# A macaron layer on one core: scan window, replicated rows through DRAM, tile order and the start of job 0

## The chip, the cores and the metric

The kernel runs on one core of one Trainium2 chip. The metric is the device time of one execution in microseconds; times are medians over repeated runs. Five parts of the core matter: TensorE (PE, matrix products), VectorE (DVE), ScalarE (ACT, activations and copies), GpSimd (POOL, elementwise work on SBUF) and SyncE (SP), whose queue issues nearly all DMAs. Each works through its own instructions in program order and waits on semaphores for the others.

## What is computed

Three sublayers on x of 4 x 1024 tokens and 128 features: a mixture of experts at half weight, a state-space mixer, the mixture again.

```python
x = x + 0.5 * ffn(layernorm(x))
x = x + attn(layernorm(x))
x = x + 0.5 * ffn(layernorm(x))

# ffn: 64 experts of 88 inner rows, top 8 of 64 by sigmoid scores inside the best 4 of 8 groups
rw = route(x)                                        # tokens x experts, zero where not chosen
expert_out = silu(x @ Wg[e].T) * (x @ Wu[e].T) @ Wd[e].T
out = sum_e(expert_out * rw[:, e]) + mlp(x, Sg, Su, Sd)      # shared part: 176 rows, weight 1

# attn: D = 128 channels, N = 64 states
left, right = split(x @ W_up + b_up); x = silu(conv3(left))
delta = softplus(x @ W_delta + b_delta); Bm = x @ W_B + b_B; Cm = x @ W_C + b_C
h_t = exp(delta * A) * h_(t-1) + delta * Bm * x;  y_t = sum_n(h_t * Cm)
out = ((y + D_skip * x) * silu(right)) @ W_down + b_down
```

## The kernel before

**Blocks, jobs and tiles.** Tokens are cut into 8 blocks of 512. A job is one mixture sublayer on one block: 16 jobs, first the 8 of the first mixture, with those of the second set between and behind them as their blocks get through the mixer (`JOBS`). All experts' inner rows lie together: 5632 routed rows (44 tiles of 128) and 176 shared ones, 46 tiles in all. `SLOTS` is 736, one tile each, and every engine's main loop runs over them. For tile t, PE makes gate and up products in split fp16 (high weights by high and low x, low weights by high x: three products each, `gate_up`, recorded at L488 as all PE work), ACT makes silu (L758), DVE the product of both (L920, `prod`), POOL multiplies a routed tile by the rows of routing weights (L1049, `hidden`), and PE adds the down product into one bank, three slots later (`LAG`, `downs_at`). The second shared tile is merged: its 48 gate rows and 48 up rows share one tile, so it has no up products. In job 0, down products wait for the routing of that job and are made up later by a table.

**Weights.** They arrive as twelve quads of four tiles in the memory called `arena` and are split into fp16 highs (ACT, L764, `high_halves`) and lows (DVE, L955, `low_halves`), for later quads at the slots in `HIGHS` and `LOWS`.

**Preparing a job.** The steps MEAN, VAR (variance and logits), RSTD (logarithm and exponential on ACT, a Newton step on POOL), SCALE (rstd spread by PE, applied by DVE at L817), SPLIT (x into fp16 high, ACT L672, and low, POOL L1019), TANH, ROUTE (23 steps on DVE) and ROWS_OUT (weight rows by PE) are put into slots by a planner that works from fixed tables. Job 0 goes through the first of them ahead of slot 0. `product_at` looks for a slot that may take an extra product: inside the scans only the third slot of a macro of four, or the third or fourth of one of five.

**The mixer and the scans.** For each block a chain of steps (LN_MEAN to EXPS) gives delta (`m_sq`), delta times x (`m_cent`, called dx here) and B and C rows (`bc_sb`). One scan runs over the 512 tokens with 4 states of 32 channels on the 128 partitions. A macro is 4 of the 64 states for all 128 channels, so four scans, one for each group of 32 channels: PE spreads B (`spread`), DVE multiplies by dx (L939) and scans (L949), four times each, two at the start of its first slot and one each in its second and third, ACT makes the decays (L750), POOL multiplies by the C rows (L1060), PE adds up the channels (`add`). There are 16 macros to a block and 128 in all, laid over the slots from `FIRST_SLOT` 74 to `LAST_SLOT` 664, so each takes four or five slots.

**SP's queue.** delta and dx must stand in four copies, one for each group of 32 partitions. SP makes 16 copies of 32 x 512 for each (L439, L444) between SBUF tiles, from iteration 14 of the 16 of a block. C rows go to DRAM (L431) and come back, four DMAs for each macro (L455), two macros deep (`C_RING`); the first wait in each such load is for POOL's terms of two macros before. All in one queue, in this order:

```python
if k == 12: store_bc(n)
if k == 14: replicate(n)
load_c_rows(m + C_RING - 1)
```

Of the kernel before, what the change touches and what calls it, by code (L numbers as in the profile page):

```python
# [12 lines left out]
P = 128  # L13
# [16 lines left out]
TILES = -(-ROWS // P)  # L30
QUAD = 4
# [3 lines left out]
LOWS = {1: 1, 5: 2, 6: 3, **{QUAD * (c - 2): c for c in range(4, QUADS)}}  # L35
# [18 lines left out]
FIRST_SLOT, LAST_SLOT = 74, 664  # L54
# [16 lines left out]
EXTRA = {"first job": 11, "first block": 54, "first decays": 64, "last job": LAST_SLOT + 9}  # L71
GAPS = sorted([*range(16, 54, 5), *range(58, FIRST_SLOT, 4), *map(macro_start, range(MACROS))])
# [52 lines left out]
ROUTED = {0: 5}  # L125
for _slot, _part in enumerate(LAST_PARTS):
    put(PREPARE, _slot, 0, ROUTE, *_part, False)
put(PREPARE, ROUTED[0], 0, ROWS_OUT)
SPLITS, SCORED = {0: 0}, {0: 0}
for _j in range(1, NJOBS):  # L130
    _layer, _blk = JOBS[_j]
    _last = _j == NJOBS - 1
    if not _last:
        ROUTED[_j] = next(s for s in range(_j * TILES - 4, 0, -1) if s not in TAKEN and
                          IN_MACRO.get(s, (0, 2, 5))[1:] in ((2, 4), (2, 5)))
        TAKEN.add(put(PREPARE, ROUTED[_j], _j, ROWS_OUT))
    _at = max(SPLITS[_j - 1] + 3, ROUTED[_j - 1] - 10, 7, MIXED_AT[_blk] + 2 if _layer else 0)
# [3 lines left out]
    SCORED[_j] = put(PREPARE, _exp + 3, _j, TANH)  # L141
# [8 lines left out]
LN_MEAN, LN_VAR, LN_RSTD, LN_SPREAD, LEFT, RIGHT, TAP, CONV, CONV_X, DELTA, BC, EXPS = range(12)  # L150
for _n in range(NBLK):
    if _n == 0:
        _steps = {LN_MEAN: 50, LN_VAR: 52, LN_RSTD: EXTRA["first block"], LN_SPREAD: 56, LEFT: 58, RIGHT: 58, TAP: 58,
                  CONV: 59, CONV_X: 60, DELTA: 62, BC: 62, EXPS: EXTRA["first decays"]}
# [14 lines left out]
    for _s, _length in ((LN_SPREAD, 70), (CONV, 180), (BC, 76)):  # L169
        longer(_steps[_s], _length)  # L170
    for _s, _at in _steps.items():
        put(MIXER, _at, _n, _s)
# [33 lines left out]
for _j in range(1, NJOBS - 1):  # L206
    if _j == 1:
        _laid = [(18 + 4 * k, *_part) for k, _part in enumerate(LAST_PARTS)]
    elif _j == 2:
        _laid = [(SCORED[2] + 3 + 3 * k, *_part) for k, _part in enumerate(  # L210
# [5 lines left out]
    assert _laid[-1][0] < ROUTED[_j] < _j * TILES - 2  # L216

def downs_at(slot):
# [3 lines left out]
    if slot <= 11:  # L223
        return {6: (0,), 7: (1,), 8: (2, 3), 9: (4,), 10: (5, 6), 11: (7, 8)}.get(slot, ())
# [8 lines left out]
def routed_before(tile):  # L233
    j, i = divmod(tile, TILES)
    return j * ROUTED_TILES + min(i, ROUTED_TILES)

def macaron(nc, x_in, w_up, w_delta, w_bc, w_down, vecs_in, a_log, gate_wt, gate_bias,
            weights_in, wd_in, states_in, fold_in, eye_in, centre_in, out):
    ctx = ExitStack()  # L240
    with ctx:
# [12 lines left out]
        def part(at, k):  # L254
# [3 lines left out]
        rep = [[part(WAYS * (D_RING + U_RING), 2 * WAYS * n + k) for k in range(2 * WAYS)] for n in range(2)]  # L258
        c_row = [part(WAYS * (D_RING + U_RING + 4), k) for k in range(C_RING)]
# [42 lines left out]

        s_x = [sem(f"x_loaded{k}") for k in range(2)]
# [11 lines left out]
            "logits_stored", "tanh_ready", "score_ready", "rows_spread", "weight_rows"))  # L315
# [834 lines left out]
```

## Time and profile before

| | us |
|---|---|
| median of three runs | 2007.21 (2006.14 to 2010.03) |
| the profiled execution | 2010.34 |
| its span, first to last instruction | 2008.5 |
| first gate product of tile 0 | 18.2 |
| products of tiles 0 to 73, ahead of the scans | 21.0 to 198.8 |
| scan stage, products of tiles 74 to 663 | 206.9 to 1840.2 |
| tiles behind the scans | to 2002.4 |

The product of DVE at L920 is made once for each tile in order, so its start times tell at which tile the kernel stands. Engines' busy times say how full a stretch is, not who sets its pace: for that one looks at what ended each idle time. The granted TensorE clock is at its full 2.4 GHz in nearly all of the span; short stretches at 1.2 GHz stand in the head.

### The profile page before, as it was taken

The numbers are of one execution on the slowest core, as the hardware profiler recorded it, in microseconds if no ns is written. First come the engines' busy times: TensorE is split into PE (matmuls) and PEld (weight loads), VectorE is DVE, ScalarE is ACT, GpSimd is POOL, SyncE is SP. The second block draws the span as 40 slices with busy tenths as digits, with TensorE's granted clock in tenths as the row PEclk, the third lists the DMA queues.
The fourth block names the chain that finished last, engine by engine and source line by source line (L and its number), as shares of the span: only waits on it lengthen the run. The fifth ranks groups of instructions, "written<-read, shape, count | busy, mean of one in ns | idle before, by whom it ended". The sixth has DMA issues, their size and how long they took to land.

```text
span 2008.5 us, 25684 instructions
## 1 busy us (share of the span) xinstructions
PE 1916.1 (95%) x7888; PEld 816.3 (41%) x7888; DVE 1673.4 (83%) x2553; ACT 1241.0 (62%) x1867; POOL 1633.2 (81%) x1623
## 2 busy tenths in 40 slices
PE   7999899999999999999999999999999999999999
PEld 3444333444334443343434433444344334334444
DVE  4645898899999998899999999899998989997533
ACT  4435667666776676676766766666667666664322
POOL 3646788898888899888988999788898898988454
PEclk9999999999999999999999999999999999999999
DMA  6001110210020002100110012000200120010000
GB/s 244 0 1 35 40 22 22 60 31 19 22 61 27 21 22 56 40 22 16 45 50 22 22 33 57 27 22 22 67 23 16 32 64 27 22 32 6 1 6 6
DMA packets 43338, 68.46 MB, mean 34 GB/s; under 512 B 13632, under 2 KB 14400, under 8 KB 42816
## 3 DMA queue, kind: packets, MB, share of 16 engines
q1 hardware_dynamic: 43200, 66.82, 11.6%
q8 instruction: 62, 1.02, 0.2%
q14 instruction: 76, 0.62, 0.1%
HBM read 45.80 MB, written 4.19 MB: 25 GB/s over the span
## 4 chain that ended last, share of the span: by engine, by line
PE 40%; DVE 12%; issue 7%; POOL 5%; ACT 5%; SPq 3%; DMA 0%; DVEq 0%; ACTq 0%; POOLq 0%
PE bank L488 40%; DVE arena L949 3%; DVE bank L939 3%; POOL arena L1060 2%; DVE hid L920 2%; POOL hid L1049 2%; DVE route L836 2%; ACT arena L750 2%; SPq L444 2%; SPq L439 1%; ACT L783 1%; ACT silu_g L758 1%; SPq L455 0%; ACT L799 0%; DMA arena<-bc_rows 0%
## 5 line engine op out<-in xcount | busy, mean ns | idle before, releaser
L1049 POOL TENSOR_TENSOR hid<-hid,rw 128x512 f32<-128x512 f32 x704 | 895.8, 1285 | 167.6 <-DVE hid L920 127.1
L758 ACT ACTIVATE silu_g<-bank 128x512 f32<-128x512 f32 x736 | 426.7, 596 | 623.6 <-PE bank L488 620.5
L488 PE MATMUL bank<-hid,wd 128*128 128x512 f32 x1472 | 759.0, 599 | 15.6 <-DVE x L929 8.0
L1060 POOL TENSOR_TENSOR arena<-arena 128x512 f32<-128x512 f32 x512 | 653.1, 1277 | 114.5 <-DVE arena L949 41.6
L920 DVE SCALAR_TENSOR_TENSOR hid<-bank,silu_g 128x512 f32<-128x512 f32 x736 | 488.2, 680 | 253.5 <-PE bank L488 150.7
L488 PE MATMUL bank<-xh,wu_high 128*128 128x512 f16 x1440 | 431.0, 381 | 40.7 <-DVE hid L920 39.1
L488 PE MATMUL bank<-xh,wg_high 128*128 128x512 f16 x1472 | 442.0, 382 | 16.2 <-ACT silu_g L758 12.6
L939 DVE TENSOR_TENSOR bank<-bank,arena 128x512 f32<-128x512 f32 x512 | 354.7, 693 | 25.4 <-PE bank L488 19.1
L488 PEld LDWEIGHTS bank<-hid,wd 128*128 128x128 f32 x1472 | 271.5, 190 | 158.1 <-issue 53.3
L949 DVE TENSOR_TENSOR_SCAN arena<-arena,carry,bank 128x512 f32<-128x512 f32 x256 | 327.7, 1280 | 9.0
L750 ACT ACTIVATE arena<-arena,a_neg 128x512 f32<-128x512 f32 x512 | 327.4, 710 | 1.4
L949 DVE TENSOR_TENSOR_SCAN arena<-arena,bank 128x512 f32<-128x512 f32 x256 | 312.4, 1220 | 9.1 <-ACT arena L750 0.3
L488 PEld LDWEIGHTS bank<-xh,wg_high 128*128 128x128 f16 x1472 | 133.1, 98 | 450.1 <-issue 291.7
L488 PE MATMUL bank<-xh,wg_low 128*128 128x512 f16 x736 | 280.2, 381 | 0.0
L488 PE MATMUL bank<-xh,wu_low 128*128 128x512 f16 x720 | 273.7, 380 | 0.0
L488 PEld LDWEIGHTS bank<-xh,wu_high 128*128 128x128 f16 x1440 | 135.4, 98 | 228.6 <-DVE hid L920 74.9
L783 ACT ACT_TABLE_LOAD x132 | 169.4, 1283 | 2.4
L799 ACT ACT_TABLE_LOAD x132 | 169.4, 1283 | 2.3
L488 PE MATMUL bank<-arena,fold 128*32 128x512 f32 x1024 | 136.4, 605 | 0.4 <-POOL arena L1060 0.3
L488 PEld LDWEIGHTS bank<-xh,wg_low 128*128 128x128 f16 x736 | 72.3, 98 | 88.0 <-issue 1.9
L488 PEld LDWEIGHTS bank<-xh,wu_low 128*128 128x128 f16 x720 | 70.6, 98 | 85.8 <-issue 1.4
L1058 POOL COPY carry<-arena 128x1 f32<-128x1 f32 x256 | 49.6, 194 | 62.8 <-DVE arena L949 29.5
(102 smaller groups left out, 847.7 us busy)
## 6 DMA issues: line engine op xcount, KB each, us to landing
arena<-bc_rows SPq DMA_DIRECT2D x512, 64.0 KB, 2.0
arena<-m_sq SPq DMA_DIRECT2D x128, 64.0 KB, 2.0
arena<-m_cent SPq DMA_DIRECT2D x128, 64.0 KB, 2.0
arena<-weights_in SPq DMA_DIRECT2D x11, 512.0 KB, 11.3
wd<-wd_in SPq DMA_DIRECT2D x2, 1472.0 KB, 12.4
bc_rows<-bc_sb SPq DMA_DIRECT2D x8, 256.0 KB, 2.2
out<-x SPq DMA_DIRECT2D x8, 256.0 KB, 2.1
x<-x_in SPq DMA_DIRECT2D x1, 1792.0 KB, 20.0
```

Of the source, the lines that this page charges most:

```text
L444: sp.dma_start(rep[n % 2][WAYS + c][s * CH:(s + 1) * CH, :], m_cent[c * CH:(c + 1) * CH, :])\
L488: return pe.matmul(dst, lhsT, rhs, start=start, stop=stop)
L750: act.activation(decay[WAYS * (u % D_RING) + c], rep[n % 2][c], ACT.Exp, scale=a_neg[:, c * SETS + q:c * SETS + q + 1]).then_inc(s_dec, 1)
L758: act.activation(silu_g[to, t % S_RING * BLK:(t % S_RING + 1) * BLK], bank[of, at(("g", t)), :], ACT.Silu, scale=1.0 / WS).then_inc(s_silu, 1)
L783: act.preload_act_table_set("natural_log_exp_and_others")
L799: act.preload_act_table_set("silu_and_others")
L920: dve.scalar_tensor_tensor(hid[rows, t % H_RING * BLK:(t % H_RING + 1) * BLK], bank[rows, at(("g" if both else "u", t)), :], 1.0 / WS if i ...
L939: dve.tensor_tensor(INFLOW, SPREAD, rep[n % 2][WAYS + c], ALU.mult).then_inc(s_dbx, 1)
L949: dve.tensor_tensor_scan(state[WAYS * (u % U_RING) + c], decay[WAYS * (u % D_RING) + c], INFLOW, carry[:, q, c:c + 1] if n % 2 else 0.0, A ...
L1049: pool.tensor_tensor(h, h, rw[:, j % 2 * BLK:(j % 2 + 1) * BLK], ALU.mult).then_inc(s_hid, 1)
L1058: pool.tensor_copy(carry[:, q, c:c + 1], s[:, BLK - 1:BLK]).then_inc(s_kept, 1)
L1060: pool.tensor_tensor(s, s, c_row[u % C_RING], ALU.mult).then_inc(s_term, 1)
```

## The change

- **Scans.** `FIRST_SLOT` 66 and `LAST_SLOT` 672: the same 128 macros over 606 slots. The steps of the first mixer block move two to four slots earlier, the preparation of jobs and the routing pieces are laid anew by the planner's rules, and ROWS_OUT may come two slots later.
- **Replicated rows.** delta and dx are each stored to DRAM by one DMA, as 32 rows of 8 KB (the four groups side by side), and loaded by one DMA that names those 32 rows four times. The semaphores of 16 copies become one each. ACT waits for the stores before it overwrites the sources.
- **C rows** of a macro are loaded by one DMA instead of four, and the load stands ahead of the block's store and copies in SP's loop.
- **Shared tiles first.** They become tiles 0 and 1 of each job, the merged one being tile 1; routed tiles follow. The weights are laid out that way by the host.
- **Start of job 0.** Logit products leave the variance step, squares are made ahead of the centred copy, DVE makes both halves of the first quad and the low half of x, three routing steps come ahead of slot 0, the rest in eight pieces over slots 0 to 7, and PE makes products of zeros (`keep_warm`) at four places.

Cut to its core:

```diff
+SHARED_TILES, MERGED = 2, 1
-LOWS = {1: 1, 5: 2, 6: 3, **{QUAD * (c - 2): c for c in range(4, QUADS)}}
+LOWS = {1: 1, 7: 2, 9: 3, 11: 4, 13: 5, **{QUAD * (c - 2): c for c in range(6, QUADS)}}
-FIRST_SLOT, LAST_SLOT = 74, 664
+FIRST_SLOT, LAST_SLOT = 66, 672
-EXTRA = {"first job": 11, "first block": 54, "first decays": 64, "last job": LAST_SLOT + 9}
+EXTRA = {"first job": 13, "first block": 52, "first decays": 60, "last job": LAST_SLOT + 9}
-ROUTED = {0: 5}
-for _slot, _part in enumerate(LAST_PARTS):
+FIRST_PARTS = ((3, 7), (7, 9), (9, 12), (12, 14), (14, 17), (17, 18), (18, 20), (20, 23))
+ROUTED = {0: 7}
+for _slot, _part in enumerate(FIRST_PARTS):
...
-        ROUTED[_j] = next(s for s in range(_j * TILES - 4, 0, -1) if s not in TAKEN and
+        ROUTED[_j] = next(s for s in range(_j * TILES - 2, 0, -1) if s not in TAKEN and
...
-        return {6: (0,), 7: (1,), 8: (2, 3), 9: (4,), 10: (5, 6), 11: (7, 8)}.get(slot, ())
+        return {3: (0,), 4: (1,), 8: (2,), 9: (3, 4), 10: (5, 6), 11: (7, 8)}.get(slot, ())
...
             def replicate(n):
+                for ready, rows, source, stored in ((s_dl, delta_rows, m_sq, s_dlst), (s_dx, dx_rows, m_cent, s_dxst)):
+                    sp.wait_ge(ready, n + 1)
+                    sp.dma_start(rows[n].rearrange("p (c e) -> c p e", c=WAYS), source[:, :]).then_inc(stored, 16)
                 if n >= 2:
                     sp.wait_ge(s_scan, WAYS * SETS * (n - 1))
-                sp.wait_ge(s_dl, n + 1)
-                for c in range(WAYS):
-                    for s in range(WAYS):
-                        sp.dma_start(rep[n % 2][c][s * CH:(s + 1) * CH, :], m_sq[c * CH:(c + 1) * CH, :])\
-                            .then_inc(s_rep[n % 2], 16)
...
+                for rows, to, stored, done in ((delta_rows, rep_delta, s_dlst, s_rep), (dx_rows, rep_dx, s_dxst, s_rep_x)):
+                    sp.wait_ge(stored, 16 * (n + 1))
+                    sp.dma_start(to[n % 2], rows[n].unsqueeze(0).broadcast_to([WAYS, CH, WAYS * BLK])).then_inc(done[n % 2], 16)
...
-                for s in range(WAYS):
-                    row = STATE + WAYS * q + s
-                    sp.dma_start(c_row[u % C_RING][s * CH:(s + 1) * CH, :],
-                                 bc_rows[row:row + 1, n * BLK:(n + 1) * BLK].broadcast_to([CH, BLK]))\
-                        .then_inc(s_crow[u % C_RING], 16)
+                rows = bc_rows[STATE + WAYS * q:STATE + WAYS * (q + 1), n * BLK:(n + 1) * BLK]
+                sp.dma_start(c_row[u % C_RING], rows.unsqueeze(1).broadcast_to([WAYS, CH, BLK])).then_inc(s_crow[u % C_RING], 16)
...
-                n, k = m // SETS + 1, m % SETS
-                if n < NBLK:
-                    if k == 12:
-                        store_bc(n)
-                    if k == 14:
-                        replicate(n)
                 if m + C_RING - 1 < MACROS and m:
                     load_c_rows(m + C_RING - 1)
+                n = m // SETS + 1
+                if n < NBLK:
+                    if IN_MACRO[MIXED_STEPS[n][BC]][0] == m:
+                        store_bc(n)
+                    if IN_MACRO[MIXED_STEPS[n][EXPS]][0] == m:
+                        replicate(n)
...
+            def keep_warm(count):
+                for _ in range(count):
+                    mm(SPREAD, xh[:, 3 * BLK:3 * BLK + P], xh[:, 3 * BLK:4 * BLK])
...
+            pe.wait_ge(s_zeros, 1)
+            keep_warm(7)
             pe.wait_ge(s_centre, 16)
+            prepare(0, MEAN)
+            keep_warm(2)
             pe.wait_ge(s_const, 2)
...
+            prepare(0, VAR)
+            pe.wait_ge(s_gate_w, 16 * 3)
+            dst = free_bank(("logits", 0))
+            pe.wait_ge(s_cent, 1)
+            logit_products(dst).then_inc(s_logits, 1)
+            keep_warm(3)
+            prepare(0, SCALE)
+            keep_warm(7)
...
+            dve.memset(xh[:, 3 * BLK:], 0.0).then_inc(s_zeros, 1)
             dve.wait_ge(s_gate_w, 16 * 3)
             dve.wait_ge(s_const, 3)
+            first_highs()
+            low_halves(0)
             prepare(0, SCALE)
-            low_halves(0)
+            first_split()
+            prepare(0, ROUTE, 0, 3)
```

On SP the queue around block 0 and block 1 before: `m_sq` is delta, `m_cent` dx, `bc_rows` the C rows in DRAM, `arena` the copies' place.

```order
L431 DMA bc_rows<-bc_sb 128x512
L439 DMA arena<-m_sq 32x512 x16
L444 DMA arena<-m_cent 32x512 x16
L455 DMA arena<-bc_rows 32x512 x52
L431 DMA bc_rows<-bc_sb 128x512
L455 DMA arena<-bc_rows 32x512 x8
L439 DMA arena<-m_sq 32x512 x16
L444 DMA arena<-m_cent 32x512 x16
```

And the same stretch of SP's queue in the change:

```order
L452 DMA delta_rows<-m_sq 4x32x512
L452 DMA dx_rows<-m_cent 4x32x512
L457 DMA arena<-delta_rows 128x1x2048
L457 DMA arena<-dx_rows 128x1x2048
L446 DMA bc_rows<-bc_sb 128x512
L466 DMA arena<-bc_rows 128x1x512 x13
L446 DMA bc_rows<-bc_sb 128x512
L466 DMA arena<-bc_rows 128x1x512
L452 DMA delta_rows<-m_sq 4x32x512
L452 DMA dx_rows<-m_cent 4x32x512
```

Thirty-two copies of a block become two stores and two loads; in block 0 they now stand ahead of the store of the B and C rows, and in block 1 they come after the C rows of macro 13 instead of 14.

PE's queue from its first instruction, before (`x,centre` is MEAN, `mean_w,sq` the variance, `gate_w_sb,cent` the logits, `eye,f_rstd` the spread of rstd):

```order
L488 MATMUL bank<-x,centre 128x512
L488 MATMUL bank<-mean_w,sq 128x1 x4
L488 MATMUL bank<-gate_w_sb,cent 128x64 x4
L488 MATMUL bank<-eye,f_rstd 128x128 x4
L488 MATMUL bank<-xh,wg_high 128x512 x2
```

And in the change, with the zero products named `bank<-xh`:

```order
L497 MATMUL bank<-xh 128x512 x7
L497 MATMUL bank<-x,centre 128x512
L497 MATMUL bank<-xh 128x512 x2
L497 MATMUL bank<-mean_w,sq 128x1 x4
L497 MATMUL bank<-gate_w_sb,cent 128x64 x4
L497 MATMUL bank<-xh 128x512 x3
L497 MATMUL bank<-eye,f_rstd 128x128 x4
L497 MATMUL bank<-xh 128x512 x7
L497 MATMUL bank<-xh,wg_high 128x512 x2
```

Nineteen zero products stand at four places ahead of the first gate product; the others keep their order.

## Rows read from the trace of the kernel before

**Rows 1.** The page's first line.

```profile
span 2008.5 us, 25684 instructions
```

**Rows 2.** Windows: length; busy of PE, PEld, DVE, ACT, POOL; clock; DMA share, GB/s.

```profile
0.00:18.20 18.20, 7.81 (x27) 5.82 (x28) 1.89 (x3) 8.18 (x17) 2.65 (x12) 1.00 0.86 330
...
206.90:1840.20 1633.30, 1564.25 (x6531) 653.13 (x6532) 1502.57 (x2210) 1095.88 (x1610) 1437.58 (x1448) 1.00 0.12 32
1840.20:2002.30 162.10, 159.60 (x616) 72.21 (x615) 62.23 (x118) 49.46 (x86) 89.97 (x75) 1.00 0.01 2
```

**Rows 3.** DVE products, three windows: count, ns min/median/max, first and last start us.

```profile
L920 DVE SCALAR_TENSOR_TENSOR hid<-bank,silu_g x74: 672/691/694, 21.0 to 198.8; 128x512 f32<-128x512 f32 x73, 64x512 f32<-64x512 f32 x1
...
L920 DVE SCALAR_TENSOR_TENSOR hid<-bank,silu_g x590: 664/680/696, 206.9 to 1838.1; 128x512 f32<-128x512 f32 x193, 64x512 f32<-64x512 f32 x4
...
L920 DVE SCALAR_TENSOR_TENSOR hid<-bank,silu_g x70: 673/691/694, 1843.5 to 2000.3; 128x512 f32<-128x512 f32 x69, 64x512 f32<-64x512 f32 x1
```

**Rows 4.** Timeline of PE, one tile: start us, us, then what.

```profile
197.21 0.59 PE L488 MATMUL bank<-xh,wg_high 128*128 128x512 f16 x2
...
198.51 1.02 PE L488 MATMUL bank<-hid,wd 128*128 128x512 f32 x2
199.36 0.38 PE L488 MATMUL bank<-bs,states_sb 128*128 128x512 f16 x1
```

**Rows 5.** Groups of the scan stage: busy us, mean ns; idle before, releasers.

```profile
L1049 POOL TENSOR_TENSOR hid<-hid,rw 128x512 f32<-128x512 f32 x564 | 714.6, 1281 | 18.9 <-DVE hid L920 10.5 <-DVE route L836 3.8 <-DVE denom L874 1.5
```

**Rows 6.** Timeline of the head, job 0 ahead of its first tile.

```profile
6.58 0.59 ACT L662 ACTIVATE sq<-bank 128x512 f32<-128x512 f32 x1
...
7.43 0.63 ACT L764 ACTIVATE wg_high<-arena 128x512 f16<-128x512 f32 x1 [0.26 <-DMA arena<-weights_in]
...
9.02 1.95 PE L488 MATMUL bank<-gate_w_sb,cent 128*128 128x64 f32 x8
11.00 0.26 ACT L650 ACTIVATE f_var<-bank,eps 128x4 f32<-128x4 f32 x1 [2.42 <-PE bank L488]
...
15.13 0.69 DVE L817 TENSOR_TENSOR cent<-cent,bank 128x512 f32<-128x512 f32 x1 [15.13 <-PE bank L488]
...
16.56 1.48 POOL L1019 TENSOR_TENSOR xh<-cent,xh 128x512 f16<-128x512 f32 x1 [3.69 <-ACT xh L672]
...
18.18 1.01 PE L488 MATMUL bank<-xh,wg_high 128*128 128x512 f16 x2 [3.19 <-POOL xh L1019]
...
19.41 1.06 PE L488 MATMUL bank<-xh,wu_high 128*128 128x512 f16 x2
```

**Rows 7.** Timeline, the weight rows of job 0.

```profile
33.57 1.72 PE L488 MATMUL bank<-eye,route 128*64 128x128 f32 x16 [3.06 <-DVE route L836]
```

**Rows 8.** Timelines of ACT, DVE and POOL at the first scans.

```profile
199.97 5.01 ACT L750 ACTIVATE arena<-arena,a_neg 128x512 f32<-128x512 f32 x8
...
206.92 1.29 DVE L920 SCALAR_TENSOR_TENSOR hid<-bank,silu_g 128x512 f32<-128x512 f32 x2 [2.78 <-ACT silu_g L758]
...
209.94 0.18 POOL L1058 COPY carry<-arena 128x1 f32<-128x1 f32 x1 [9.13 <-DMA arena<-bc_rows]
```

**Rows 9.** Timelines of POOL and of SP's queue, block 1, macros 12 to 14.

```profile
370.64 1.27 POOL L1036 TENSOR_TENSOR m_cent<-m_sq,conv_x 128x512 f32<-128x512 f32 x1
...
379.09 10.02 SPq L439 DMA_DIRECT2D arena<-m_sq  x16
389.15 10.96 SPq L444 DMA_DIRECT2D arena<-m_cent  x16
...
390.15 0.19 POOL L1058 COPY carry<-arena 128x1 f32<-128x1 f32 x1 [1.48 <-DVE arena L949]
```

**Rows 10.** Waits, whole run: waiter, releaser, us in total, times, longest.

```profile
POOL carry L1058 <- DMA arena<-bc_rows: 13.7, 4, 9.1
...
POOL arena L1060 <- DMA arena<-bc_rows: 7.5, 3, 4.2
```

**Rows 11.** DMA issues by line: count, KB each, median us to landing.

```profile
bc_rows<-bc_sb SPq DMA_DIRECT2D x8, 256.0 KB, 2.2
```

More of the change, by code:

```diff
@@ L170 @@
         longer(_steps[_s], _length)
+    MIXED_STEPS.append(_steps)
     for _s, _at in _steps.items():
@@ L301, in macaron @@
         bc_rows = nc.dram_tensor("bc_rows", [P, TOKENS], F32).ap()
+        delta_rows, dx_rows = [nc.dram_tensor(name, [NBLK, CH, WAYS * BLK], F32).ap() for name in ("delta_rows", "dx_rows")]
         s_x = [sem(f"x_loaded{k}") for k in range(2)]
@@ L514, in prepare @@
                     pe.wait_ge(s_sq, j + 1)
-                    variance(dst, sq)
-                    for t in range(SUB):
-                        i = mm(dst[:, BLK // 2 + t * EXPERTS:BLK // 2 + (t + 1) * EXPERTS], cent[:, t * P:(t + 1) * P],
-                               gate_w_sb[:, :])
+                    i = variance(dst, sq)
+                    if j:
+                        i = logit_products(dst)
                     i.then_inc(s_var, 1)
@@ L569, in gate_up @@
                     pe.wait_ge(s_xlo, j + 1)
-                for w, name, ready in ((wg, "g", s_g), (wu, "u", s_u))[0:2 if i < TILES - 1 else 1]:
+                for w, name, ready in ((wg, "g", s_g), (wu, "u", s_u))[0:2 if i != MERGED else 1]:
                     dst = free_bank((name, t))
@@ L1082, in _ @@
                         mixer_step(n, step)
-                if t % TILES < ROUTED_TILES:
+                for n, step in MIXER.get(t, ()):
+                    if step == EXPS and n == 0:
+                        mixer_step(n, step)
+                if t % TILES >= SHARED_TILES:
                     hidden(t)
@@ L1109 @@
     col = lambda v: v.reshape(P, 1)
-    all_rows = [np.concatenate([rows(a["Wg"]), a["Sg"]], axis=0), np.concatenate([rows(a["Wu"]), a["Su"]], axis=0),
-                np.concatenate([rows(a["Wd"].transpose(0, 2, 1)), a["Sd"].T], axis=0)]
-    wg, wu, wd = [np.concatenate([w, np.zeros((TILES * P - ROWS, P), w.dtype)], axis=0) for w in all_rows]
-    last, half = (TILES - 1) * P, P // 2
-    wg[last + half:] = wu[last:last + half]
-    wd[last + half:], wd[last:last + half] = wd[last:last + half].copy(), 0.0
+    none = np.zeros((SHARED_TILES * P - SHARED, P), a["Sg"].dtype)
+    wg, wu, wd = [np.concatenate([shared, none, rows(routed)], axis=0) for shared, routed in (
+        (a["Sg"], a["Wg"]), (a["Su"], a["Wu"]), (a["Sd"].T, a["Wd"].transpose(0, 2, 1)))]
+    at, half, end = MERGED * P, MERGED * P + P // 2, (MERGED + 1) * P
+    wg[half:end] = wu[at:half]
+    wd[half:end], wd[at:half] = wd[at:half].copy(), 0.0
     wd = wd.reshape(TILES, P, P).transpose(1, 0, 2).reshape(P, TILES * P)
```

110 lines of the change are left out of this document (64 added, 46 removed).

## The prediction

> **What bounds the kernel now.** I read the span and the windows by stage first, then the products L920 (one for each of the 736 tiles) as time marks, then the timelines of the head and of the first scans, and last the SP queue with what POOL waits for. All sums are made in the profiled execution, whose span is 2008.5 us [rows 1] in a run of 2010.34 us; the median of the three timed runs is 2007.21, 3.1 us below that run. So a forecast for the median is 2007.2 plus the changes.
>
> TensorE is the bound, with three different amounts of loss. In the last stretch, where no scans run, it is busy 159.6 of 162.1 us; in the scan stage 1564 of 1633 us, with VectorE at 1503 (92%) and GpSimd at 1438 (88%) beside it [rows 2]. The product marks give the pace: behind the scans 70 products from 1843.5 to 2000.3, 156.8 / 69 = 2.27 us a tile; in the scan stage 590 products and 128 macros, 1633.3 / 128 = 12.76 us a macro of 4.61 tiles, 2.77 us a tile; ahead of the scans 74 products from 21.0 to 198.8, 177.8 / 73 = 2.44 us a tile [rows 2, 3]. A clean tile is 2.15 us of TensorE, 1.30 from its gate products to its down product and 0.85 for that [rows 4]. So the head loses 18.2 us before the first gate product [rows 6] and up to 0.3 us a tile after it, the scan stage is one in which three engines take turns at being late, and the tail loses next to nothing.
>
> **Term 1, 16 more tiles inside the scan stage.** The stage goes from 590 to 606 tiles with the same 128 macros. It takes tiles from the stretches ahead and behind, where each costs 2.27 us (the tail's pace; ahead it is 2.44). What one costs inside has bounds from two sides: above, the same 2.27 if TensorE sets every macro; below, 0.68 us, its VectorE product (the median in [rows 3]), if VectorE sets it and TensorE has the room. Sorting the 590 products into macros by the table of starts, the 50 macros of four tiles last 11.84 us on average and the 77 of five (without the last one) 13.40: 592 + 1032 + 9 for the last = 1633, the stage [rows 2, 3]. The difference is 1.56, but the normalisation and mixer products stand mostly in five-tile macros, since `product_at` wants their third or fourth tile, so part of the 1.56 is theirs. I take 1.3, between 0.68 and 2.27 and nearer to the measured difference. Gain 16 x (2.27 - 1.3) = **-15.5 us**; at 0.68 it is -25, at 1.56 -11, at 2.27 nothing.
>
> **Term 2, the start of job 0.** The chain today, from one landmark to the next: squares from 6.58 to 7.17, variance products, logit products from 9.02 to 10.97, variance read at 11.00, normed block at 15.13, its low half on GpSimd 16.56 to 18.04, first gate product at 18.18 [rows 6]. The change puts the squares ahead of the centred copy (-0.5), takes the 1.95 us of logit products out of the path to the variance, and moves the low half from GpSimd (1.48) to VectorE (0.69): 18.2 - 0.5 - 1.95 - 0.8 = 14.9. The zero products (7, 2, 3 and 7 of them) keep TensorE at work ahead of and between these steps. The variance products and the spread of rstd ran at 1.2 GHz, by the spacing of the products behind them (the clock column of [rows 2] reads 1.00 there, which these spacings contradict): the f16 products stand 0.41 us apart at the head (three from 18.18 to 19.41) and 0.22 in the clean tile (six in 1.30) [rows 4, 6], so warm these steps save up to 2 us more. That gives 13 us if the clock is up by then, 15.7 if not, because the last seven zero products then end late (7 x 0.41 = 2.9 us behind the spread). VectorE now makes both halves of the first four tiles before the normed block, four operations of 128x512 at about the 0.69 of the one at 15.13, from the landing of the weights at 7.43, done by 10.2 [rows 6]: hidden, since the spread is not there before 11 to 13.
>
> The next stop is routing. Today TensorE stands until the weight rows of job 0 can be made at 33.57, because every tile's down product needs them [rows 7]. With the change the two shared tiles come first and need no weight rows, the rows are made behind tile 7 instead of tile 5, and three of the 23 routing steps are made before tile 0. VectorE sets this stretch: from its first product at about 15 it has 8 products (5 us), 4 low halves (2.6) and the other 20 steps (7 us), so the rows come at about 29.6, 4 us earlier, and TensorE is ahead by two more gate-and-up pairs less half of one (1.95) and two down products (1.7) when they come. Together 7.6 us by tile 20. I take **-7.5 us**. Bounds: -12 if the warm clock also removes the slow stretch behind 33.57, -3 if routing pieces and low halves (2 and 3 now come at tiles 7 and 9) collide and TensorE waits again at tile 8.
>
> **Term 3, the first scans.** Product 73 stands at 198.8 and product 74 at 206.92 [rows 3, 8]: 8.1 us for a tile, 5.9 lost. Most is ScalarE's: eight decays, 5.01 us, between two table loads [rows 8]; the change keeps them all. GpSimd waits until 209.94 for the first C rows [rows 8], 9.13 us idle, because they stand in SP's queue behind 32 copies. With one load for each array the copies are four instructions. That wait goes; of its 9.1 us the first 5.9 pass while the other engines stand for the decays anyway, so I take the rest, **-3**, with 0 and -6 as ends. The mixer of block 0 also starts only 6 tiles (13 us) instead of 10 ahead of the first scan, which is what the second rival is about.
>
> **Term 4, SP's queue at the end of each block.** The copies of delta and dx take SP 10.02 + 10.96 us, and the C rows of the next macro come behind them [rows 9]. GpSimd waited 13.7 + 7.5 us in all for C rows [rows 10]; without the 9.1 of the first scans 12 us are left, in six places. Behind the change the C rows stand ahead of the copies, and the copies are two stores and two loads. A store of 128 rows of 2 KB lands in 2.2 us [rows 11], and the first 18.2 us moved 330 GB/s at a share of 0.86 [rows 2], so 384 GB/s with all engines: 1 MB in 2.7 us. By these rows dx, ready at 371.9, is stored at 374.5 and loaded by about 380, where today its last copy is issued at 400. The waits go; half of GpSimd's wait reaches TensorE, which is a tile ahead: **-6 us** (0 to -12).
>
> **Term 5, the end.** The last tile was the merged shared one, which needs no GpSimd; it is now a routed one with a hidden product of 1.28 us [rows 5] in the chain behind the last gate product: **+1.3**. The merged tile's missing up products are only moved.
>
> Edits with one answer: the later ends of routing and weight rows (two tiles later) lean on the two shared tiles that no longer need rows, and cost nothing while a row copy ends before tile 2 of its job; the C rows in one load save SP issue time, and SP isn't waited for there.
>
> **Sum.** -15.5 - 7.5 - 3 - 6 + 1.3 = -30.7; 2007.2 - 30.7 = **1976.5**, I say 1977.
>
> **Rival 1, the tiles inside cost what they cost outside.** TensorE at 96% in the stage speaks for it; the difference of 1.56 between five- and four-tile macros speaks against. Then term 1 is 0 to -4 and terms 3 and 4 are part of the same slack and go too; the head remains: 2007.2 - 7.5 - 3 + 1.3 - 2 = 1996.
>
> **Rival 2, the loads are narrow (slower).** The new loads name their source as four pieces of 32 rows, the stores their target likewise. If such a copy runs on four of the 16 DMA engines, the rate is 384 / 4 = 96 GB/s: 1 MB in 10.9 us, a store of 256 KB in 2.7 us. In block 1 delta is ready at 370.6 and dx at 371.9: stores until 376, delta's load until 387, dx's until 398, and the C rows of macro 14, which now stand behind them, at about 402. GpSimd wants those at 390.15 [rows 9]. It would wait 12 us, TensorE about 9 after its one tile of lead, in seven blocks: +63. In block 0 dx would land about 33 us after ScalarE reaches tile 60 and the first scan wants it 14 after: 19 us of stall where 6 are lost now, +13. With terms 3 and 4 gone: 2007.2 - 15.5 - 7.5 + 1.3 + 63 + 13 = 2061. It decides from the point where dx's load needs over 13 us from the end of its product. No row of before has a copy of this shape: its copies have 32 or 128 rows outermost, so the traces bear neither way.
>
> The Trainium skill, DMA: Bandwidth & Descriptors, in the section on why a DMA increments its semaphore by 16, says that a copy gets the largest number of engines, at most 16, that divides the counts of the slowest dimension on both sides; for these loads that is 4. By that rule the sum would be the 2061 of this rival; by the landing of the wide copies it is 1977.
>
> **Rival 3, TensorE's clock or the route.** The stretch before tile 20 stays as long as now because the row products come no earlier: term 2 is -3. That is inside the range: 1981.
>
> **Chances.** Forecast, with rival 3 in it, 0.61; rival 1, 0.18; rival 2, 0.21. The range: the forecast's own terms reach from about 1962 (-25, -12, -6, -12 not all at once) to 1988; with rival 1 the range is 1963 to 2003, which leaves out rival 2 and the tails. About 0.2% (4 us) is what a measurement of this kernel can tell from no change. Faster by more than that: 0.76 (the forecast and most of rival 1); within it 0.04; slower 0.20.
>
> **What the profile would show.** The first gate product between 13 and 15.7 us; the product of tile 20 seven to eight us earlier than now; a scan stage of 1633 - 6 - 3 + 16 x 1.3 = about 1645 us for 606 tiles; the tail's pace unchanged. Landing times of the new loads near 4 us would confirm term 4, of 11 us and more would mean rival 2, with GpSimd's wait for C rows over 60 us in all. I am wrong on term 1 if five-tile macros grow to over 13.6 us, and on term 2 if TensorE still stands for over 3 us before the weight rows of job 0.

## The result, and the profile after

The changed kernel takes **2130.52 us** (median of 4 runs, 2128.19 to 2131.93) where the kernel before takes 2007.38 in the same comparison: 1.0605 of it, 95% interval 1.0592 to 1.0617. It is 123 us slower; the forecast was 30 us faster. The profiled run was 2131.84 us, its span 2130.1.

The page of the change, first the span and the busy times [rows 1], then three of its DMA issues (KB each, and a landing time if there is one) [rows 11]:

```profile
span 2130.1 us, 25077 instructions
...
PE 1931.6 (91%) x7907; PEld 820.9 (39%) x7907; DVE 1667.9 (78%) x2557; ACT 1240.7 (58%) x1865; POOL 1629.7 (77%) x1622
...
arena<-bc_rows SPq DMA_DIRECT2D x128, 256.0 KB
arena<-delta_rows SPq DMA_DIRECT2D x8, 1024.0 KB
arena<-dx_rows SPq DMA_DIRECT2D x8, 1024.0 KB
```

The busy times of VectorE, ScalarE and GpSimd are those of before to a few us. TensorE's grew by 15.5 us, from 1916.1: it has 19 zero products more, and part of its work ran at the lower clock, as shown below. The rest of the time is waiting. The windows by stage, with the columns of [rows 2], cut at product 66 (the first inside the scans) and product 672:

```profile
21.00:204.84 183.84, 156.20 (x616) 73.18 (x615) 91.22 (x202) 77.98 (x138) 89.66 (x79) 0.93 0.13 45
204.84:1978.13 1773.29, 1611.99 (x6656) 673.80 (x6657) 1507.94 (x2216) 1105.40 (x1624) 1455.56 (x1464) 0.97 0.09 32
1978.13:2130.00 151.87, 145.88 (x561) 65.72 (x559) 58.23 (x112) 44.68 (x78) 82.54 (x69) 1.00 0.01 4
```

The scan stage was to be 1645 us and is 1773. Sorted into macros as in the prediction, 120 of the 127 last 10 to 17 us, as they did; in each of seven blocks one, the 15th of its 16 (macros 14, 30, 46, ... 110), lasts 24 to 33 us. What is waited for there, the waits over the whole run (in total, times, longest) [rows 10]:

```profile
POOL carry L1105 <- DMA arena<-bc_rows: 95.8, 5, 29.6
POOL arena L1107 <- DMA arena<-bc_rows: 50.2, 3, 18.7
DVE bank L971 <- DMA arena<-dx_rows: 24.3, 1, 24.3
ACT arena L784 <- DMA arena<-delta_rows: 14.9, 1, 14.9
```

Eight waits of GpSimd for C rows, 146 us, where there were 21 (13.7 + 7.5). One is the first scans' (29.6); the other seven, one in each block, are 17.9, 13.6, 18.3, 18.7, 15.4, 17.9 and 14.6, together 116.4. The stop in block 1, in the timelines of SP's queue, GpSimd and PE [rows 9]:

```profile
371.27 0.54 SPq L457 DMA_DIRECT2D arena<-delta_rows  x1
373.83 0.52 SPq L457 DMA_DIRECT2D arena<-dx_rows  x1
374.40 0.51 SPq L466 DMA_DIRECT2D arena<-bc_rows  x1
...
404.49 0.18 POOL L1105 COPY carry<-arena 128x1 f32<-128x1 f32 x1 [17.89 <-DMA arena<-bc_rows]
...
408.63 2.05 PE L497 MATMUL bank<-eye,f_rstd 128*128 128x128 f32 x8 [14.69 <-POOL f_rstd L1058]
```

SP issues delta's load, dx's load and the C rows of macro 14 within 3.6 us, so its own queue is as short as the forecast had it. But the C rows are there only 30 us after their issue, behind the two loads. TensorE then stands for 14.7 us, and its next product takes 2.05 us where the same one took 1.16 in the warm head: it starts again at 1.2 GHz (granted clock 0.52 in the window from 404 to 414). In block 0 the same queue stops three engines, in the timelines of SP, ACT, DVE and POOL [rows 8]:

```profile
174.40 0.48 SPq L446 DMA_DIRECT2D bc_rows<-bc_sb  x1
201.44 1.07 SPq L466 DMA_DIRECT2D arena<-bc_rows  x2
...
190.58 5.00 ACT L784 ACTIVATE arena<-arena,a_neg 128x512 f32<-128x512 f32 x8 [14.93 <-DMA arena<-delta_rows]
...
200.98 0.70 DVE L971 TENSOR_TENSOR bank<-bank,arena 128x512 f32<-128x512 f32 x1 [24.30 <-DMA arena<-dx_rows]
...
206.06 0.18 POOL L1105 COPY carry<-arena 128x1 f32<-128x1 f32 x1 [29.55 <-DMA arena<-bc_rows]
```

Here the store of the B and C rows stands behind both loads, and SP, which waits for that store, can issue the first C loads only 27 us after it.

The head did what was said. PE's timeline [rows 6, 7]:

```profile
1.19 3.07 PE L497 MATMUL bank<-xh 128*128 128x512 f16 x7 [1.19 <-DVE xh L1002]
4.09 1.02 PE L497 MATMUL bank<-x,centre 128*128 128x512 f32 x2
...
9.67 1.16 PE L497 MATMUL bank<-eye,f_rstd 128*128 128x128 f32 x8 [1.10 <-POOL f_rstd L1058]
...
13.05 0.59 PE L497 MATMUL bank<-xh,wg_high 128*128 128x512 f16 x2 [0.70 <-issue]
...
29.04 1.98 PE L497 MATMUL bank<-eye,route 128*64 128x128 f32 x16 [3.75 <-DVE route L868]
```

The first gate product stands at 13.05 (forecast 13 to 15.7, before 18.18), the weight rows at 29.04 (29.6, before 33.57), the product of tile 20 at 66.7 (before 74.1).

### The profile page after: what moved, and what is told of

Same layout as the page of the kernel before. It is cut to its first block, busy times and chain, and to the rows that moved or that the text cites. A ratio compares the mean times of both kernels' runs of the same rounds, so it can differ in the third digit from the quotient of the medians.

```text
span 2130.1 us, 25077 instructions
## 1 busy us (share of the span) xinstructions
PE 1931.6 (91%) x7907; PEld 820.9 (39%) x7907; DVE 1667.9 (78%) x2557; ACT 1240.7 (58%) x1865; POOL 1629.7 (77%) x1622
## 3 DMA queue, kind: packets, MB, share of 16 engines
q8 instruction: 62, 1.02, 0.2%
## 4 chain that ended last, share of the span: by engine, by line
PE 39%; DVE 9%; DMA 6%; issue 5%; POOL 4%; ACT 3%; DVEq 0%; SPq 0%; ACTq 0%; POOLq 0%
PE bank L497 39%; DMA arena<-bc_rows 5%; DVE arena L981 3%; DVE bank L971 2%; POOL arena L1107 2%; DVE hid L952 2%; POOL hid L1096 2%; DVE route L868 2%; ACT arena L784 1%; DMA dx_rows<-m_cent 1%; ACT L815 1%; ACT silu_g L792 1%; ACT L831 0%; POOL m_cent L1083 0%; POOL m_sq L1081 0%
## 5 line engine op out<-in xcount | busy, mean ns | idle before, releaser
L497 PE MATMUL bank<-hid,wd 128*128 128x512 f32 x1472 | 768.8, 605 | 95.1 <-POOL hid L1096 90.0
L784 ACT ACTIVATE arena<-arena,a_neg 128x512 f32<-128x512 f32 x512 | 327.3, 710 | 16.4 <-DMA arena<-delta_rows 14.9
```

What stands on the lines that cost most here:

```text
L497: return pe.matmul(dst, lhsT, rhs, start=start, stop=stop)
L784: act.activation(decay[WAYS * (u % D_RING) + c], rep[n % 2][c], ACT.Exp, scale=a_neg[:, c * SETS + q:c * SETS + q + 1]).then_inc(s_dec, 1)
```

## The experiments

Two theories at the start: the loads run on few DMA engines and hold up what is queued behind them (rival 2 of the prediction), or the stops have another cause (the order of SP's queue, the later mixer, the wider window). "Wide" below means the change with each DRAM copy cut so that 32 rows or more stand outermost in its source and target.

**Wide copies.** Four stores, four loads, four C loads for each one of the change:

```diff
-sp.dma_start(rows[n].rearrange("p (c e) -> c p e", c=WAYS), source[:, :]).then_inc(stored, 16)
+for c in range(WAYS):
+    sp.dma_start(rows[n][:, c * BLK:(c + 1) * BLK], source[c * CH:(c + 1) * CH, :]).then_inc(stored, 16)
...
-sp.dma_start(to[n % 2], rows[n].unsqueeze(0).broadcast_to([WAYS, CH, WAYS * BLK])).then_inc(done[n % 2], 16)
+for s in range(WAYS):
+    sp.dma_start(to[n % 2][s * CH:(s + 1) * CH, :], rows[n]).then_inc(done[n % 2], 16)
```

> The change with the same bytes through DRAM, but every store, load and C row load cut into four pieces whose outermost count is 32 on both sides (4 stores and 4 loads for delta, the same for dx, 4 C row loads for a macro). Theory N (the one-DMA form runs on 4 of the 16 DMA engines and the queue behind it waits): the loads end within about 4 us of their issue, GpSimd's wait for C rows falls from 146 us to under 20, the pause between products 65 and 66 from 30.3 us to under 12, time 1975 to 1995 us. Rival D (the round trip through DRAM is itself slow, whatever the pieces): stalls stay, time above 2090 us.

1994.93 us (1993.45 to 1999.89, 4 runs), 0.9944 [0.9925, 0.9964] of before. The same bytes at the same places in the program, 135.6 us less than the change, at the upper edge of what theory N expected. The loads took somewhat longer than its 4 us. Its waits for these copies, and its page's landing times:

```profile
POOL carry L1110 <- DMA arena<-bc_rows: 7.8, 1, 7.8
...
DVE bank L976 <- DMA arena<-dx_rows: 3.8, 1, 3.8
```

```profile
arena<-delta_rows SPq DMA_DIRECT2D x32, 256.0 KB, 4.7
arena<-dx_rows SPq DMA_DIRECT2D x32, 256.0 KB, 7.7
```

Both waits are at the first scans; in the seven blocks there is none.

**Two pieces outermost.** Each load as two, each with its source repeated twice instead of four times:

```diff
-sp.dma_start(to[n % 2], rows[n].unsqueeze(0).broadcast_to([WAYS, CH, WAYS * BLK])).then_inc(done[n % 2], 16)
+for h in range(2):
+    sp.dma_start(to[n % 2][h * P // 2:(h + 1) * P // 2, :],
+                 rows[n].unsqueeze(0).broadcast_to([2, CH, WAYS * BLK])).then_inc(done[n % 2], 16)
```

> The change with each load cut into two DMAs whose source names the 32 rows two times (outermost count 2 instead of 4); everything else as in the change. Theory N (the outermost count is the number of engines): packets of the loads run two at a time, an array needs 20 us or more, GpSimd's waits for C rows grow by some 20 us in each block, total 2250 to 2350 us. Rival M (two DMAs use eight engines, or any load of this size is slow): not above 2135 us.

2287.02 us (one run), as theory N expected. Its waits:

```profile
POOL carry L1107 <- DMA arena<-bc_rows: 189.2, 5, 47.6
POOL arena L1109 <- DMA arena<-bc_rows: 111.0, 3, 39.8
```

How many engines work while block 0's rows are loaded is read from the windows (next to last number: mean busy share of the 16 DMA engines; last: GB/s). The change, the wide version in two stretches, and this one in two:

```profile
177.00:187.00 10.00, 2.75 (x10) 0.97 (x8) 0.00 (x0) 0.00 (x0) 0.00 (x0) 0.90 0.25 68
```

```profile
171.00:173.00 2.00, 2.00 (x9) 0.87 (x7) 1.51 (x13) 0.60 (x1) 1.69 (x2) 1.00 1.04 229
173.00:182.00 9.00, 6.86 (x26) 2.90 (x24) 4.07 (x18) 7.96 (x11) 2.54 (x2) 1.00 0.80 179
```

```profile
174.00:184.00 10.00, 4.99 (x19) 1.94 (x16) 1.78 (x13) 0.89 (x1) 1.42 (x2) 0.98 0.12 33
184.00:220.00 36.00, 1.46 (x3) 0.28 (x3) 1.92 (x2) 7.97 (x12) 0.00 (x0) 0.50 0.14 55
```

**Which copies.** Only the C loads cut into four; only delta and dx cut:

> The change with only the C row loads cut into four pieces of 32 rows; delta and dx as in the change. Theory N: the C rows still stand behind two long loads on the same four engines of the same queue, so GpSimd's waits stay at 12 to 18 us in each of the seven blocks, time 2115 to 2135 us. Rival C (the C row load itself is what is too narrow): waits vanish, time below 2030 us.

> The change with delta and dx in four pieces and the C row loads left as one DMA each. Theory N: a C row load on four engines takes about 3 us more, and has more than 10 us of slack once nothing long stands before it: within 3 us of E1, no GpSimd wait for C rows behind the first block. Rival C: GpSimd waits in many macros, 2005 us or more.

C alone: 2107.67 us (one run), below the 2115 expected, with 12.9 to 16.4 us of wait in each block still. Delta and dx alone: 1995.34 us (5 runs), 0.9943 [0.9929, 0.9957], as the fully wide version. So the narrow C load costs nothing once the loads ahead of it are wide. Behind the narrow loads its own narrowness adds 23 us (2130.5 against 2107.7); the other 113 go with the narrow stores and loads ahead of it.

**Another queue for the C rows.** From the third macro on ScalarE issues them, in one piece:

```diff
+if m is not None and s == 1 and m and m + C_RING - 1 < MACROS:
+    load_c_rows(m + C_RING - 1)
```

> The change with the C row loads from the third macro on issued from ScalarE's queue, in the second slot of the macro before, instead of from SP's; all DMAs keep their one-piece form. Theory Q (what costs is the place behind the long loads in SP's own queue, so a second queue passes them on the same engines): the waits of seven blocks fall from 116 us in all to under 25, the 30 us pause at the first scan stays, time 2015 to 2045 us. Rival B (the four engines are simply full, whatever the queue): waits stay, time above 2100 us.

2071.08 us (one run), between what the two theories expected. Its waits:

```profile
POOL carry L1113 <- DMA arena<-bc_rows: 63.3, 6, 27.3
POOL arena L1115 <- DMA arena<-bc_rows: 25.2, 5, 8.5
```

Without the 27.3 of the first scans, 61 us are left where the change has 116: 6.8 to 10.3 us in each block, and a few short ones. So about half of these waits goes with the place behind the loads in one queue, and about half stays in another queue, as it would if the same engines are still busy with the loads. The Trainium skill, DMA: Bandwidth & Descriptors, under Queues, rings and completion order, says that SP's and ScalarE's queues are served by the same engines in turn; a wait that is halved and not gone fits that, though no row here shows the turns themselves.

**The kernel before, with the change's copies alone.** One store and one load for each array in place of 32 copies, nothing else:

```diff
-for c in range(WAYS):
-    for s in range(WAYS):
-        sp.dma_start(rep[n % 2][c][s * CH:(s + 1) * CH, :], m_sq[c * CH:(c + 1) * CH, :])\
-            .then_inc(s_rep[n % 2], 16)
+sp.dma_start(rows[n].rearrange("p (c e) -> c p e", c=WAYS), source[:, :]).then_inc(stored, 16)
+sp.dma_start(to[n % 2], rows[n].unsqueeze(0).broadcast_to([WAYS, CH, WAYS * BLK])).then_inc(done[n % 2], 16)
```

> The kernel before with one part of the change alone: delta and dx stored and loaded by one DMA each (one-piece form), at the old place in SP's loop, with old tiles, window and C row loads. Theory N: loads of 10 to 16 us each end some 33 us behind the products, C rows behind them, +10 to +15 us in each of seven blocks and +8 to +15 at the first scan, time 2085 to 2125 us. Rival W (the long loads hurt only in the wider scan window): under 2025 us.

2099.47 us (one run), 92 more than before and in the range of theory N: the copies alone do most of the damage, without the window or the order of the tiles.

```profile
POOL carry L1058 <- DMA arena<-bc_rows: 45.6, 4, 13.4
ACT arena L750 <- DMA arena<-delta_rows: 44.7, 8, 9.6
POOL arena L1060 <- DMA arena<-bc_rows: 39.0, 3, 15.7
```

**The kernel before, with wide DRAM copies**, placed at the 12th macro and behind the C load there:

> The kernel before with term 4 alone, in the four-piece form: delta and dx through DRAM in 4 stores and 4 loads each, started at the 12th macro of a block, and the C row load ahead of them in SP's loop. Theory A (GpSimd's waits for C rows were hidden in its own slack): the waits go from 21 us to under 9 and the time stays at 2004 to 2010 us. Rival F (the forecast's terms 3 and 4, -9 us): 1996 to 2001 us.

2002.22 us (6 runs), 0.997 [0.9959, 0.9982]. GpSimd's waits for C rows fall from 13.7 + 7.5 to 2.2 us, the scan stage of the profiled run from 1633.3 to 1624.9: 5.2 us of gain in the medians, between the two ranges expected. The 2.2 us are at the first scans, where 9.1 stood; product 74 still comes 8.2 us behind product 73, so nothing is gained there. The gain is in the blocks.

**The old 32 copies at the change's places** (C loads in four pieces):

> The change with delta and dx copied between SBUF tiles by 16 DMAs each, as before, at the change's places in SP's loop, C rows in four pieces: the road through DRAM undone. Theory: SP needs 21 us for the 32 copies instead of 7, which the seven later blocks have room for (38 us), and the first has not: dx there some 12 us later than in E1, so a pause of 18 to 24 us between products 65 and 66 against 9.9, total 2000 to 2010 us. Rival: as E1 within 3 us, the road through DRAM buys nothing.

2026.77 us (4 runs), 1.0099 [1.0085, 1.0114], more than the 2000 to 2010 expected. GpSimd waits 49 us for C rows (15.0 at the first scans, 3.1 to 6.5 in each block). So at the change's places the wide DRAM copies are worth 32 us, against 5 in the kernel before.

**The window back to 74 to 664; the zero products away** (both on the wide version):

> E1 (all DMAs in four pieces) with the scans in the old window, tiles 74 to 664: term 1 alone, undone. Theory S (a tile inside the scans costs 1.5 to 1.6 us, outside 2.3, so 16 tiles are worth 11 us, and the earlier start gives some 3 of them back in waits for dx and C rows): 2001 to 2005 us, no wait for dx at the first scan, means of four- and five-tile macros as in E1 (11.8 and 13.4). Rival T (a tile inside costs 1.3 or less, as the forecast took it): 2008 us or more. Rival U (TensorE bound, worth nothing): 1993 to 1997 us.

> E1 without the 19 zero products. Theory H (they bring the clock to 2.4 GHz before job 0's own products): first gate product 1 to 2.5 us later than E1's, total 1996 to 1999 us. Rival V (VectorE's routing sets the first eight tiles whatever TensorE's clock): the head is level again by tile 20, total within 1 us of E1.

The old window: 2006.13 us (11 runs), 0.9993 [0.9984, 1.0001], between the ranges of theories S and T; 16 tiles inside are worth 11.2 us. Without zero products: 1998.01 us (5 runs), 0.9947 [0.9933, 0.9961]. The medians make them worth 3.1 us, but this interval overlaps the wide version's; in the profiles tile 20's product comes 2.2 us later without them (69.0 against 66.8). PE's timeline without them:

```profile
4.02 2.04 PE L502 MATMUL bank<-x,centre 128*128 128x512 f32 x2 [4.02 <-DMA centre<-centre_in]
...
14.98 1.01 PE L502 MATMUL bank<-xh,wg_high 128*128 128x512 f16 x2 [2.22 <-issue]
```

The mean takes 2.04 us at 1.2 GHz where it takes 1.02 behind zero products, the gate pair 1.01 instead of 0.59.

**Two attempts to do better.** The first C rows ahead of the first loads, with the scans from tile 68; the scans until tile 674:

> E1 with the first block's B and C rows made and stored one tile ahead of delta (BC at tile 59), its first C rows loaded between the stores and the loads of delta and dx, and the scans from tile 68 instead of 66. Theory: the 7.8 us wait for C rows and the 3.8 us wait for dx at the first scan go, of which 2 to 5 us reach the end, less 1.5 for two tiles less in the window: 1991 to 1994 us. Rival: the waits are hidden by the decays, 1995 to 1998 us.

> E1 with the scans from tile 66 to 674 instead of 672. Theory S (0.7 us for each tile taken in): 1.4 us under E1, 1992 to 1996 us; this is the candidate for a version that beats both.

1996.74 us (5 runs), 0.9946 [0.9933, 0.9959], and 1997.78 us (5 runs), 0.995 [0.9936, 0.9963]: neither is told apart from the wide version, and neither reached its theory's range (the first is in its rival's). In the first the C wait at the first scans is gone and a dx wait of 5.3 us stands in its place.

**The order of the tiles.** One thing didn't add up: with the old window the wide version is 8 us ahead at tile 20 and has no wait for a copy, yet it is no faster than before, and its scan stage lasts 1639.1 us where the kernel before with wide copies needs 1624.9. Two runs put the shared tiles back to the end of each job, at both windows:

```diff
-SHARED_TILES, MERGED = 2, 1
+MERGED = TILES - 1
...
-FIRST_PARTS = ((3, 7), (7, 9), (9, 12), (12, 14), (14, 17), (17, 18), (18, 20), (20, 23))
-ROUTED = {0: 7}
+FIRST_PARTS = ((3, 7), (7, 13), (13, 16), (16, 18), (18, 23))
+ROUTED = {0: 5}
```

> The change with wide loads (outermost count 32), window 66 to 672 and zero products, but with the two shared tiles at the end of each job as in the kernel before: the merged one last, weight rows of job j due four tiles ahead of the job and not two, of job 0 behind tile 5 and not tile 7, routing of job 0 in the five old pieces. Theory O, the order of the tiles costs about 14 us inside the scans (a merged tile has no up products and lets TensorE rest one gate-to-down step; at the head of a job it meets the routing and normalisation of the next one, at the end it doesn't): scan stage about 1643 us where the wide version has 1656.8, the head 3 to 4 us longer (product of tile 20 at about 70 and not 66.8), the end 1 us shorter, in all about 1985 us. Rival P, the new placing of the steps (earlier mixer and normalisation steps, another division of routing) costs them and the order nothing: scan stage 1655 to 1660 us, in all about 1998 us.

> The same with the scans from tile 74 to 664 as in the kernel before, so that beside the kernel before only the wide DRAM copies, the zero products with the order of the first steps, and the mixer's placing differ. Theory O: scan stage of 590 tiles about 1625 us, as in the kernel before with wide DRAM copies alone (1624.9), in all 1996 to 1999 us. Rival P: 1637 to 1640 us, in all about 2009 us. Between this run and the shared-last version with the wider window, 16 tiles differ: at 1.56 us for a tile inside and 2.27 outside that is 11 us.

**1985.29 us** (4 runs, 1983.86 to 1988.78), 0.9886 [0.9873, 0.99], for the window 66 to 672, and 1994.11 us (5 runs), 0.9925 [0.9912, 0.9939], for 74 to 664. The order, with the due times of routing and weight rows that go with it, costs 9.6 and 12.0 us. Theory O was right about the order, but not in its parts: at the window 66 to 672 the stage was to be about 1643 us and tile 20's product at about 70, and they are 1649.2 and 66.9, so that the expected total of 1985 was met by two misses that cancel. At the old window the total is 2 us below the range. The scan stage, window 66 to 672, shared tiles first and then last:

```profile
184.50:1841.20 1656.70, 1594.92 (x6656) 669.16 (x6657) 1509.10 (x2215) 1105.22 (x1624) 1457.65 (x1464) 1.00 0.13 34
```

```profile
184.60:1833.80 1649.20, 1594.12 (x6656) 669.79 (x6657) 1507.66 (x2216) 1104.54 (x1624) 1455.76 (x1463) 1.00 0.13 34
```

and window 74 to 664, the same two:

```profile
199.30:1838.40 1639.10, 1569.46 (x6531) 653.24 (x6532) 1494.42 (x2194) 1097.59 (x1610) 1433.89 (x1444) 0.99 0.14 34
```

```profile
201.50:1824.00 1622.50, 1558.95 (x6531) 653.14 (x6532) 1495.82 (x2193) 1095.84 (x1611) 1435.32 (x1444) 1.00 0.13 35
```

The work is the same, the stage 7.5 and 16.6 us longer. At the wider window nearly all of it is idle time of TensorE (its busy time differs by 0.8 us). At the old window 10.5 of the 16.6 are busy time for the same 6531 products, at a granted clock of 0.99 against 1.00, and 6.1 are idle. The granted clock of the whole span was 0.993 to 0.996 in the 11 runs with the shared tiles first, and 0.997 in all 5 with them last. The product marks drift apart in steps. At the old window they are of about 1 to 4 us, several of them where one job of 46 tiles passes into the next (at job 4 from -1.6 to +2.7); at the wider one 9.7 us come between tiles 226 and 258, where job 4 passes into job 5, and part of that is lost again later. What is late there is only partly seen: at the old window TensorE's weight loads wait 9.7 us for `cent` with the shared tiles first and 0.7 with them last, but 2.2 in both at the wider one. The mechanism stays open. In the head the new order gives little or nothing: with the shared tiles last the weight rows come at 26.37, and tile 20's product stands at 66.9 where it is at 66.8 with them first (at the old window 68.5 and 66.1, with the first tile's product already 1.2 us later). PE's timeline with the shared tiles last, window 66 to 672:

```profile
13.37 0.59 PE L502 MATMUL bank<-xh,wg_high 128*128 128x512 f16 x2 [0.70 <-issue]
...
26.37 1.09 PE L502 MATMUL bank<-eye,route 128*64 128x128 f32 x16 [3.05 <-DVE route L873]
```

The version with wide copies, the wider window, zero products and the shared tiles last beats both kernels. The medians make a chain from before to after: wide copies with their earlier start -5.2 (2002.2), the new start and places -8.1 (1994.1), 16 tiles more inside -8.8 (1985.3), shared tiles first +9.6 (1994.9), narrow copies +135.6 (2130.5). Each step is the difference of two medians, good to 2 or 3 us.

## Why the prediction was wrong, point by point

**The choice between forecast and rival 2 failed.** The forecast let the loads land like the wide copies of [rows 11], 1 MB in 2.7 us, and gave the narrow reading 0.21. The prediction itself noted that no row of before has a copy of this shape, so [rows 11] and [rows 2] bore on wide copies alone and were no evidence for this one. Term 4 was the step: it was to bring -6, and the narrow stores and loads brought +135.6 in all, the first scans of term 3 included.

**Rival 2 had the mechanism, and its sizes were too small** (2061 against 2130.5). The order was as told: stores, delta's load, dx's load, C rows behind them, GpSimd late in seven blocks. Against the wide version the scan stage is 116.5 us longer (1773.3 - 1656.8) and product 66 stands 20.4 us later (204.84 against 184.47), for which the rival had 63 and 13. Three things in it missed. First the rate: it took 96 GB/s for four engines from the rate of the first 18 us. The share is the 0.25 that it expected, but the windows of block 1 show 69 GB/s at first and 92 only later:

```profile
372.00:382.00 10.00, 9.95 (x52) 4.79 (x50) 9.39 (x14) 4.56 (x8) 9.76 (x11) 1.00 0.26 69
382.00:396.00 14.00, 11.95 (x61) 4.99 (x59) 10.95 (x14) 8.90 (x14) 4.52 (x5) 1.00 0.25 92
```

It has the C rows at 402 and they came at 404.5, but that is close by luck: it starts delta's load at 376, and SP issued it at 371.3. From there to the C rows it allowed 26 us and 33 passed. GpSimd asked for them at 386.6 and not at 390.15, and waited 17.9 us there and 16.6 in the mean of the seven blocks, not 12. Second, the clock behind a stop, which it put at nothing. TensorE did absorb about what the rival said: in block 1 it stands for 14.7 of GpSimd's 17.9 us, and over the stage its idle time is 99.5 us above the wide version's (161.3 against 61.8), 17 less than the 116.4 of waits. But its busy time is 17.1 us longer for the same 6656 products (1612.0 against 1594.9), at a granted clock of 0.97 against 1.00. The two cancel by accident, and the stage grew by 116.5. Third, it took the wide version as the forecast has it, 1985 without terms 3 and 4, and that version takes 1995.

**Term 1, 16 tiles inside** (-15.5): -11.2 with the shared tiles first, -8.8 with them last, by the medians (the profiled spans differ by 14.1 and 5.3). The profiles place it: inside, the 16 tiles cost 17.6 us (1656.7 - 1639.1) or 26.7 (1649.2 - 1622.5), 1.1 and 1.7 each around the 1.3 forecast (the 1.1 is too low by what the run at the old window lost by its lower clock of 0.99); outside, they cost 31.7 and 32.0 (the stretches ahead of and behind the scans), 2.0 each and not the 2.27 of the tail's pace. Its bounds (-25 to 0) hold, and five-tile macros of the wide version (13.39) stayed under the 13.6 that would have refuted it.

**Term 2, the start** (-7.5): tile 20's product came 7.4 us earlier. The size is right and half of its reasons is not. The two tiles that need no weight rows, to which it gave TensorE's lead, gave little or nothing, as the shared-last runs show. Of the 5.1 us of the first gate product (18.18 to 13.05) the run without zero products has 3.2 (14.98, where the prediction had 14.9 for the steps alone), so the zero products brought the other 1.9. How the rest of the 7.4 divides over the early halves and the pieces of routing no run shows. The mean at full speed was outside its picture: it let the clock be up by the variance, and the clock was up at 4.09.

**Terms 3 and 4 with wide copies** (-9): -5.2 in the kernel before, all of it from the blocks, so term 4 was nearly right for wide copies (-6) and term 3 (-3) brought nothing: with the C wait down to 2.2 us the first scans came no earlier. In the wide version the C wait of 9.1 us [rows 8] isn't gone but 7.8, since the first C rows come later, and the pause there is 9.9 us where it was 8.1. Put ahead of the loads, the C rows are waited for no more, and dx is.

**Term 5, the end** (+1.3): from the last product to the end 6.20 us before, 6.56 after: +0.4.

**What the prediction put at nothing** was the new order of the tiles: "cost nothing" for the later weight rows, "only moved" for the missing up products. It cost 9.6 us, the largest part of why the wide version brings 12.5 of the 30.7.

**Rival 1** (1996) lies 1 us from the wide version, by accident: its reason, tiles inside as dear as outside, is refuted by both pairs of windows. Its sum also keeps the -3 of term 3, which its own words give up; without it the rival is at 1999.

## What to carry to other kernels

Fewer DMA instructions are not fewer microseconds: before one copy takes the place of many, look at the outermost count on both sides, and cut the copy so that enough rows stand outermost for all engines (32 here, where 16 worked). When no row of a trace has a copy of the new shape, the rows of another shape say nothing for it, and the rule that names the shape deserves the larger chance. A small load queued behind a large one on the same engines lands after it, so a copy that is off the path is priced by who stands behind it; and a reordering that leaves all work the same still needs a price where stages meet.

## What the runs showed of the hardware that was not expected

- **Sixteen engines were not four times four.** While the 8 KB rows are loaded, 16 engines move 229 GB/s at first and 179 at a share of 0.80, 4 move 68 and later 92, 2 move 33 and later 55 (shares 0.12 and 0.14): for each busy engine 14, 17 to 23 and 17 to 25 GB/s. Other small DMAs run in the longer windows too. The narrow copies get faster while they run; why, no run shows. The wide loads landed in 4.7 and 7.7 us, so the forecast's "near 4 us" held for one of the two.
- **A copy on few engines has no landing time in the page**, while the wide ones have; its lateness shows only in who waits for it.
- **A stop costs clock as well**: around the end of TensorE's 14.7 us wait in block 1 (404 to 414) the granted clock is 0.52, and over the run it is 0.966 where the wide version has 0.996. In the scan stage that is 17 us of TensorE's time.
